# A 64-step recurrent scan beside an exact normalisation: spare matmuls, and part of the normalisation moved to VectorE

## The chip, the cores and the metric

The kernel runs on one core of one Trainium2 chip. The metric is the device time of one execution in microseconds. The engines have short names in the profile: PE is TensorE (PEld its weight loads), DVE is VectorE, ACT is ScalarE, POOL is GpSimd, SP is SyncE.

## The reference

The input x has 64 sequences of 64 positions and 128 channels. Four blocks are added to it one after another: an attention decoder that is a recurrent scan, a mixture of 16 experts, a slot attention with three iterations, and a dense mixture of 8 experts. The change lies in the first block and at the barriers behind it. The first block, for each of the 64 sequences:

```
xs = (x - mean) / sqrt(var + eps)
for each of the 64 positions t:
    stop = stop or mean(xs[t]) == 0
    logits = [xs[t], h] @ W_attn.T + b_attn          # 64 logits
    applied = softmax(logits) @ ctx                  # ctx: 64 x 128
    comb = relu([xs[t], applied] @ W_comb.T + b_comb)
    h_new = tanh(comb @ W_ih.T + b_ih + h @ W_hh.T + b_hh)
    out[t] = 0 if stop else h_new @ W_out.T + b_out
    h = h if stop else h_new
```

Whether a mean is exactly 0 depends on the last bit of the normalised values, so the kernel computes a correctly rounded quotient for the flags, beside the ordinary normalised values that the scan uses.

## The kernel before

**Preparation (0 to 69 us).** VectorE takes the statistics of the 32 tiles of x in four chunks (stats) and normalises them (normalise), TensorE turns the tiles (turn_x), ScalarE keeps them (keep_x), VectorE forms their low halves (low_x). The context goes through the second half of W_comb once for all positions: fold, lines 1638 to 1648, adds for each of eight groups of four tiles the bias by two matmuls that contract over a single row (L1642) and four products with the folded matrix (L1646). ScalarE keeps the high half in fp16 (ew_high, L1578), VectorE the low half (ew_low, L1465). Then TensorE makes the x part of the logits (L1669), to which VectorE adds b_attn (L1519). A barrier of VectorE, ScalarE and TensorE, scan_begin, ends the preparation. GpSimd waits for it too.

**The scan.** The 64 sequences are two groups of 32, and the work of a group for one step is a half step. The four engines run the same order of half steps (scan, lines 1257 to 1269): two of them ahead, a hardware loop over steps 1 to 63 with a half step of each group, two behind. In a half step of TensorE's queue (pair, lines 1686 to 1718): L1690 turns the attention weights of the other group, L1695 and L1698 multiply the combined input with W_ih, L1702 and L1704 make the logits, L1680 is the attention (32 matmuls of 4 columns), L1712 and L1718 start the sums of the next half step. VectorE's part is pair, lines 1524 to 1545: inverse of the sum of exponents (L1527), sum of the attention's halves (L1530), relu in two halves (L1531, L1533), the weights in two halves (L1537, L1538), the largest logit (L1541), the low half of h (L1545). ScalarE's part, lines 1606 to 1619, is the exponent (L1609), the weights (L1612) and three tanh (L1616, L1618, L1619).

**GpSimd beside the scan.** From the same barrier on GpSimd sums x in a fixed order (L1317 to L1329), centres it (L1331), sums the squares (L1336 to L1347), finds the square root of the variance with two corrections and its inverse, with four powers of 32 columns each (L1363, L1365 twice, L1374), and then goes over the 32 tiles in a loop (L1384 to L1403). In each turn it splits the centred tile in two halves by Veltkamp's way (L1388 to L1390 give the high half, L1391 the low one), forms the quotient and its correction, and writes the exact quotient. Then it sums the quotients (L1406 to L1414), and VectorE makes the flags of zero means (L1556), TensorE adds them up (L1721), VectorE keeps the result (L1558). GpSimd splits b_out in three bf16 parts (L1419 to L1427) behind its sums.

**Barriers.** phase_end drains an engine, raises a semaphore and waits until all four engines have done so. Stage 2 of the phases is the scan, stage 3 the output product and the router, stage 4 the choice of experts, stage 5 the dispatch, stage 6 the experts. Stage 3 opens with ScalarE's L803.

Of the kernel before, what the change touches and what calls it, by code (L numbers as in the profile page):

```python
# [48 lines left out]
VELTKAMP = 4097.0  # L49
XHAT_BOUND = 12.0  # L50
# [48 lines left out]
def program(nc, d, out):  # L99
    ctx = ExitStack()  # L100
    with ctx:
# [25 lines left out]
        xhat = R23[:, 0:NT * C].rearrange("p (j c) -> p j c", j=NT)  # L127
        xhT = R45[:, 0:NT * C].rearrange("p (t b) -> p t b", t=NS)
# [64 lines left out]
        ctxmax, scol, b_cs, splitter = (sb(n, [P, 1]) for n in ("ctxmax", "scol", "b_cs", "splitter"))  # L193
# [7 lines left out]
        brow2 = sb("brow2", [1, 2, C], F16)  # L201
        ones1 = sb("ones1", [1, P], F16)
# [9 lines left out]
        ch = ring[1][0][:, 0:C]  # L212
        absw, mB, srow, irow = (ring[2][0][:, i * C:(i + 1) * C] for i in range(4))
        onesM, absx = (ring[2][1][:, i * C:(i + 1) * C] for i in range(2))
        brow = ring[2][1][0:1, 2 * C:3 * C]
# [759 lines left out]
        def pe_rest(pe, own):  # L975
# [56 lines left out]
            phase_end(pe, 4)  # L1032
# [14 lines left out]
            phase_end(pe, 5)  # L1047
# [202 lines left out]
        psL = [bank[g][0:BG, 0:NS] for g in range(2)]  # L1250
        psT = [bank[2 + g][:, 0:BG] for g in range(2)]
# [21 lines left out]
        def _(pool):  # L1273
# [23 lines left out]
            own(pool.memset(splitter[:], VELTKAMP))  # L1297
# [12 lines left out]
            ptt, pts = pool.tensor_tensor, pool.tensor_scalar  # L1310
            pool.wait_ge(S("scan_begun"), 3)
# [20 lines left out]
            own.sync()  # L1332

# [50 lines left out]
            with pool.Fori(0, NT) as j:  # L1384
                own.loop(j, 15)
                c, q = one(cen, j), one(xhat, j)
                rh_, rl_, rlo_ = (v[:, ds(j, 1)].to_broadcast([P, C]) for v in (rh, rl, rlo))
                own.apart(ptt(cl, c, splitter[:].to_broadcast([P, C]), ALU.mult))  # L1388
                own.apart(ptt(pr, cl, c, ALU.subtract))
                own.apart(ptt(ch, cl, pr, ALU.subtract))  # L1390
# [12 lines left out]
                own.end(NT, 15)  # L1403
# [13 lines left out]
            pool.wait_ge(s_w, 16 * 7)  # L1417
            only = [ident[:, k:k + 1].to_broadcast([P, C]) for k in range(3)]
            own(pool.tensor_copy(bout3[:], ROW["b_out"]))  # L1419
            own(ptt(cl, ROW["b_out"], bout3[:], ALU.subtract))  # L1420
            own(ptt(pr2, bout3[:], only[0], ALU.mult))
            own(pool.tensor_copy(bout3[:], cl))
            own(ptt(er, cl, bout3[:], ALU.subtract))
            own(ptt(pr, bout3[:], only[1], ALU.mult))
            own(ptt(pr2, pr2, pr, ALU.add))
            own(ptt(er, er, only[2], ALU.mult))
            own(ptt(bout3[:], pr2, er, ALU.add))  # L1427
# [5 lines left out]
        def _(dve):  # L1433
# [45 lines left out]
            own.do(dve.memset(ones1[:], 1.0))  # L1479
# [3 lines left out]
            own(stt(absx, ident[:], b_cs[:], absx, ALU.mult, ALU.add))  # L1483
# [4 lines left out]
            normalise(3)  # L1488
# [6 lines left out]
            own.do(tt(W["WcaT"], W["WcaT"], irow, ALU.mult))  # L1495
            own(tt(brow, bank[7][0:1, 2 * C:3 * C], irow[0:1], ALU.mult))
            own(dve.tensor_copy(brow2[:, 0], brow))
            tt(brow2[:, 1], brow, brow2[:, 0], ALU.subtract).then_inc(S("dve_prepared"), 1)
# [11 lines left out]
            for n in range(3):  # L1510
                low_x(n + 3)
                ew_low(n)
            low_x(6)
            low_x(7)
            for n in range(3, NG):
                ew_low(n)
            for n in range(NG):
                dve.wait_ge(S("xl_ready"), n + 1)
                tt(XL[0:NB, n * 8:(n + 1) * 8, :], bank[n % 4][0:NB, :].rearrange("b (t l) -> b t l", l=NS),  # L1519
                   battn[:].unsqueeze(1).to_broadcast([NB, 8, NS]), ALU.add).then_inc(S("xl_taken"), 1)  # L1520
            scan_begin(dve)


            def pair(a, ta_, b, tb_, end, begin):
# [39 lines left out]
        def _(act):  # L1564
# [11 lines left out]
            def ew_high(n):  # L1576
                act.wait_ge(S("ew_ready"), n + 1)
# [48 lines left out]
        def _(pe):  # L1626
# [11 lines left out]
            def fold(n):  # L1638
                if n >= 3:
                    pe.wait_ge(S("ew_taken"), n - 2)  # L1640
                for k in range(2):
                    mm(bank[4 + n % 3][:], ones1[:], brow2[:, k:k + 1].to_broadcast([1, TPG, C]), start=(k == 0),  # L1642
                       stop=False, skip_group_check=True)
                for q in range(TPG):
                    j = n * TPG + q
                    last = mm(bank[4 + n % 3][:, q * C:(q + 1) * C], ctxT[:, j * P:(j + 1) * P], W["WcaT"],  # L1646
                              start=False, stop=True, skip_group_check=True)
# [4 lines left out]
            pe.transpose(bank[7][0:1, 2 * C:3 * C], COL["b_comb"], ident[:])  # L1652
# [124 lines left out]
```

## Time and profile before

| what | value |
|---|---|
| median of 3 runs | 1220.85 us (1220.32 to 1221.79) |
| the profiled execution, its time | 1220.83 us |
| its span, first to last instruction | 1219.1 us |
| mean granted TensorE clock | 0.745 |
| busy: PE, DVE, ACT, POOL | 976.5, 765.0, 587.7, 554.0 us |
| preparation, scan and normalisation | 0 to 472 us |

The page's slices are 30.5 us each; the clock line gives the granted TensorE clock in tenths of full speed, so a 5 is 1.2 GHz and a 9 nearly 2.4 GHz. Before the first record of the clock, at 62.4 us, the page shows full speed for want of a record. In a timeline the time in brackets is how long the engine had been idle, and what released it. "x2" behind a float32 matmul counts its two passes. A timeline row that covers several instructions begins with the first and lasts to the end of the last.

### The profile page before, as it was taken

The page shows a single profiled execution, that of the slowest core. Times are in us where ns is not written, and L with a number is a line of the kernel's source. Part 1 is how long each engine was busy: PE and PEld are TensorE (multiplying, and loading weights), DVE is VectorE, ACT ScalarE, POOL GpSimd, SP SyncE. Part 2 cuts the span into 40 slices and gives each one's busy share as a digit, 9 for nine tenths or more (in the row PEclk, how much of TensorE's full clock was granted, in tenths as well). Part 3 has the DMA queues.
Part 4 walks back from the last instruction along what each step waited for, and adds up shares of the span by engine and source line. Part 5 has one row for each costly group of instructions (what it writes and reads, how often), then busy time and mean ns, then how long its engine had stood idle before and what let it go on. Part 6 is the DMA issues. An engine that isn't in the chain of part 4 may idle for free.

```text
span 1219.1 us, 33650 instructions
## 1 busy us (share of the span) xinstructions
PE 976.5 (80%) x10748; PEld 767.8 (63%) x10748; DVE 765.0 (63%) x3138; ACT 587.7 (48%) x1766; POOL 554.0 (45%) x1099
## 2 busy tenths in 40 slices
PE   2989999999999913867772766657678999999998
PEld 1677777777777713743561544445466888888887
DVE  7555555555555502478779999989965555555555
ACT  5534444444444402525666878888772222222222
POOL 2079877777777764302238485674880000000000
PEclk9965555555555555559896887878758999999999
DMA  4000000000000001010400000000000000000000
GB/s 181 1 1 0 0 0 0 0 0 0 0 0 0 0 1 52 0 70 2 173 1 1 2 1 1 1 1 2 1 0 1 9 9 9 0 9 9 9 9 9
DMA packets 3880, 17.16 MB, mean 14 GB/s; under 512 B 1009, under 2 KB 1137, under 8 KB 3057
## 3 DMA queue, kind: packets, MB, share of 16 engines
q1 hardware_dynamic: 3824, 16.52, 3.5%
q8 instruction: 23, 0.38, 0.1%
q14 instruction: 33, 0.26, 0.1%
HBM read 14.42 MB, written 2.10 MB: 14 GB/s over the span
## 4 chain that ended last, share of the span: by engine, by line
PE 29%; DVE 14%; POOL 6%; ACT 3%; issue 3%; ACTq 0%; DVEq 0%; POOLq 0%; PEldq 0%
PE bank L1205 15%; PE bank L1198 9%; DVE bn L447 2%; DVE R L728 2%; POOL rs L460 1%; POOL rs L503 1%; DVE mv L451 1%; POOL ring L512 1%; DVE ring L716 1%; PE bank L1156 1%; DVE ring L601 1%; POOL ve L459 1%; PE bank L1169 1%; POOL nm L458 1%; PE bank L1125 1%
## 5 line engine op out<-in xcount | busy, mean ns | idle before, releaser
L971 ACT ACTIVATE ring<-bank 128x512 f32<-128x512 f32 x128 | 76.6, 598 | 218.4 <-PE bank L1205 212.0
L1205 PE MATMUL bank<-zT_high_,weights_halves 128*128 x512 | 166.2, 406 | 6.5 <-DVEq L314 3.3
L1680 PEld LDWEIGHTS bank<-awb,W1B 128*128 128x128 f16 x4096 | 119.0, 104 | 22.3 <-issue 21.5
L790 DVE TENSOR_TENSOR ring<-ring,bank 128x512 f32<-128x512 f32 x128 | 88.1, 688 | 70.9 <-PE bank L1205 57.3
L1680 PE MATMUL bank<-awb,W1B 128*128 128x4 f16 x4096 | 129.6, 167 | 0.4 <-DVE awb L1538 0.4
L1198 PEld LDWEIGHTS bank<-W1B,ring 128*128 128x128 f32 x1024 | 123.0, 192 | 4.7
L1198 PE MATMUL bank<-W1B,ring 128*128 128x128 f32 x1024 | 123.3, 275 | 0.0
L778 DVE SCALAR_TENSOR_TENSOR X<-bank,R,X 128x128 f32 x256 | 72.1, 344 | 64.0 <-PE bank L1198 64.0
L1205 PEld LDWEIGHTS bank<-zT_high_,weights_halves 128*128 128x128 f32 x512 | 93.1, 191 | 24.7 <-issue 7.2
L1205 PE MATMUL bank<-zT_low,weights_halves 128*128 x256 | 102.1, 399 | 0.0
L1616 ACT ACTIVATE h<-bank,b_h 128x32 f32<-128x32 f32 x128 | 36.7, 287 | 111.1 <-PE bank L1698 111.1
L1541 DVE TENSOR_REDUCE nmax<-bank 32x1 f32<-32x64 f32 x128 | 27.2, 212 | 79.6 <-PE bank L1704 79.6
L503 POOL TENSOR_TENSOR rs<-ve,mhalf 128x4 f32<-128x4 f32 x64 | 72.1, 1127 | 5.3
L1690 PE MATMUL bank<-odd_even,weight 32*64 32x32 f32 x512 | 54.2, 292 | 19.3 <-ACT weight L1612 1.6
L1169 PE MATMUL bank<-wsq,ring 128*128 128x128 f32 x192 | 35.6, 342 | 42.0 <-ACT ring L942 42.0
L1125 PE MATMUL bank<-ident,ring 128*128 128x128 f32 x224 | 44.9, 335 | 27.0 <-ACT ring L919 24.6
L1690 PEld LDWEIGHTS bank<-odd_even,weight 32*64 32x64 f32 x512 | 40.7, 199 | 36.0 <-issue 34.2
L1125 PEld LDWEIGHTS bank<-ident,ring 128*128 128x128 f32 x224 | 33.2, 174 | 47.3 <-ACT ring L919 26.9
L919 ACT ACTIVATE ring<-R,rs 128x128 f32<-128x128 f32 x192 | 61.3, 402 | 2.5 <-POOL rs L503 2.4
L447 DVE BATCH_NORM_STATS2 bn<-R 128x6 f32<-128x128 f32 x288 | 61.9, 277 | 0.8
L1169 PEld LDWEIGHTS bank<-wsq,ring 128*128 128x128 f32 x192 | 30.0, 238 | 47.7 <-ACT ring L942 47.2
L1609 ACT ACTIVATE bank<-bank,nmax 32x64 f32<-32x64 f32 x128 | 34.3, 268 | 48.5 <-DVE nmax L1541 48.5
(380 smaller groups left out, 2397.6 us busy)
## 6 DMA issues: line engine op xcount, KB each, us to landing
X<-x_dram SPq DMA_DIRECT2D x4, 512.0 KB, 5.8
R<-ctxT_dram SPq DMA_DIRECT2D x1, 2048.0 KB, 12.4
R<-ctx_tok_dram SPq DMA_DIRECT2D x1, 2048.0 KB, 7.6
R<-condb_dram SPq DMA_DIRECT2D x1, 2048.0 KB, 7.8
W1B<-wgu_dram SPq DMA_DIRECT2D x1, 2048.0 KB, 12.3
out_dram<-X SPq DMA_DIRECT2D x8, 256.0 KB, 2.0
W1B<-wgf_dram SPq DMA_DIRECT2D x1, 1024.0 KB, 4.8
W1B<-wdn_dram SPq DMA_DIRECT2D x1, 1024.0 KB, 14.9
```

Source lines behind the costliest of these rows:

```text
L447: own.do(dve.bn_stats(bn6[w][u][:, q], one(src, n * TPG + q)))
L503: root = pool.tensor_tensor(rs[0][u][:], ve[0][u][:], mhalf[:], ALU.pow)
L778: own.do(stt(one(X, j), bank[6 + e % 2][:, q * C:(q + 1) * C], one(cw, j)[:, e:e + 1], one(X, j), ALU.mult, ALU.add))
L790: tt(ring[2 + f][e % 2][:], ring[f][e % 2][:], bank[2 + f][:], ALU.mult).then_inc(S("prod"), 1)
L919: last = act.activation(dst, src, ACT.Copy, scale=rs[0][u][:, q:q + 1])
L971: act.activation(ring[f][e % 2][:], bank[f][:], ACT.Silu).then_inc(S("ffn_silu"), 1)
L1125: last = pe.transpose(bank[u][:, q * C:(q + 1) * C], src, ident[:])
L1169: last = mm(bank[4 + u][:, q * C:(q + 1) * C], ring[2][u][:, q * C:(q + 1) * C], W["w2"], start=True, stop=True)
L1198: last = mm(bank[6 + e % 2][:, q * C:(q + 1) * C], ring[2 + f][e % 2][:, q * C:(q + 1) * C], wdn[:, e * FC + f, :], start=(f == 0), stop=( ...
L1205: last = mm(ps, wgu2[w_][:, e, at:at + P], zT2[z_][:, ds(n * 512, 512)], start=(i == 0), stop=(i == 2))
L1680: last = mm(psC[g][:, 4 * p:4 * p + 4], EWp[i][:, g * (BG // 2) + p, :], awb[g][:, 2 * p:2 * p + 2, :].rearrange("p b k -> p (b k)"), star ...
L1690: last = mm(psT[b][i * NS:(i + 1) * NS], weight[b][:], odd_even[:, i], start=True, stop=True)
```

## The change

It has three parts.

1. GpSimd's normalisation. The square root and its inverse that VectorE and ScalarE made in the preparation (sdx, rsx) take the place of three powers. The high half of a centred tile is made by VectorE, as a bitwise and with a mask of the upper 20 bits, one tile per step in the steps 10 to 41 of the scan; GpSimd waits in its tile loop for it. The mask lies in PSUM. The three parts of b_out are made ahead of the scan.
2. Preparation. VectorE adds the bias of the folded context in PSUM (ew_bias), in place of the one-row matmuls; the third part of normalise moves behind the scaling of the folded matrix.
3. Matmuls whose result nobody reads (keep_awake), each 384 columns of bf16 against W_hh's first part: one per half step behind L1718, nine in each of the first two half steps, and runs of 14, 17 and 10 between the drain and the wait at the barriers that end stages 2, 4 and 5.

```diff
-        def phase_end(eng, k):
+        def phase_end(eng, k, meanwhile=None):
             eng.drain().then_inc(s_phase, 1)
+            if meanwhile:
+                meanwhile()
             eng.wait_ge(s_phase, 4 * (k - 1))
...
-            phase_end(pe, 4)
+            phase_end(pe, 4, lambda: awake(17))
...
-            phase_end(pe, 5)
+            phase_end(pe, 5, lambda: awake(10))
...
+        mask = bank[0][:, P:2 * P]
...
+            pool.nop().then_inc(S("centred"), 1)
...
-            own(ptt(std, var, half[:], ALU.pow))
+            own(pool.tensor_copy(std, sdx[:]))
             for _ in range(2):
-                own(ptt(inv, std, minus1[:], ALU.pow))
...
-                own(ptt(ta, ta, inv, ALU.mult))
+                own(ptt(ta, ta, rsx[:], ALU.mult))
...
             with pool.Fori(0, NT) as j:
-                own.loop(j, 15)
-                c, q = one(cen, j), one(xhat, j)
+                own.loop(j, 12)
+                c, ch, q = one(cen, j), one(cen_high, j), one(xhat, j)
...
-                own.apart(ptt(cl, c, splitter[:].to_broadcast([P, C]), ALU.mult))
-                own.apart(ptt(pr, cl, c, ALU.subtract))
-                own.apart(ptt(ch, cl, pr, ALU.subtract))
+                wait_apart(pool, S("high_split"), j + 1)
                 own.apart(ptt(cl, c, ch, ALU.subtract))
...
+            def ew_bias(n):
+                dve.wait_ge(S("ew_ready"), n + 1)
+                ps = bank[4 + n % 3][:].rearrange("p (j c) -> p j c", j=TPG)
+                tt(ps, ps, beside(brows), ALU.add).then_inc(S("ew_biased"), 1)
...
             stats(3)
-            normalise(3)
...
+            own.do(tt(brows, bank[7][:, 2 * C:3 * C], irow, ALU.mult))
+            normalise(3)
...
-            for n in range(3):
-                low_x(n + 3)
-                ew_low(n)
-            low_x(6)
-            low_x(7)
-            for n in range(3, NG):
-                ew_low(n)
+            ew_bias(0)
+            for n in range(NG):
+                if n + 3 < NG:
+                    low_x(n + 3)
+                if n + 1 < NG:
+                    ew_bias(n + 1)
+                ew_low(n)
...
+            tsc(mask.bitcast(U32), ident[:].bitcast(U32), 0, HIGH12, ALU.bitwise_and, ALU.bitwise_or)\
+                .then_inc(S("mask_made"), 1)
             scan_begin(dve)
...
+                if tile is not None:
+                    tt(one(cen_high, tile).bitcast(U32), one(cen, tile).bitcast(U32), mask.bitcast(U32),
+                       ALU.bitwise_and).then_inc(S("high_split"), 1)
...
-            with dve.Fori(1, NS) as t:
-                own.loop(t - 1, 4)
-                pair(0, t, 1, t - 1, True, True)
-                pair(1, t, 0, t, True, True)
-                own.end(NS - 1, 4)
+            for first, last, split in ((1, SPLIT, False), (SPLIT, SPLIT + NT, True), (SPLIT + NT, NS, False)):
+                if split:
+                    dve.wait_ge(S("mask_made"), 1)
+                    dve.wait_ge(S("centred"), 1)
+                with dve.Fori(first, last) as t:
+                    own.loop(t - first, 4)
+                    pair(0, t, 1, t - 1, True, True)
+                    pair(1, t, 0, t, True, True, t - SPLIT if split else None)
+                    own.end(last - first, 4)
...
-                for k in range(2):
-                    mm(bank[4 + n % 3][:], ones1[:], brow2[:, k:k + 1].to_broadcast([1, TPG, C]), start=(k == 0),
-                       stop=False, skip_group_check=True)
...
+            AWAKE = 1
+            spare = [bank[6 + g][:, P:4 * P] for g in range(2)]
+
+            def keep_awake(ps, n, start):
+
+                rhs = WP["WhhT"][:].rearrange("p i c -> p (i c)")[:, 0:ps.shape[1]]
+                for _ in range(n):
+                    mm(ps, WP["WhhT"][:, 0], rhs, start=start, stop=start, skip_group_check=True)
...
+                if begin and not end:
+                    keep_awake(spare[a], 6, True)
                 if begin:
                     mm(psL[a], ident[:, a * BG:(a + 1) * BG], one(XL, ta_), start=True, stop=False)
...
                     for i in range(2):
                         mm(psC[a], WP["WcxT"][:, i], x_t, start=(i == 0), stop=False, skip_group_check=True)
+                    keep_awake(spare[a], AWAKE if end else 3 * AWAKE, False)
...
-            phase_end(pe, 2)
-            pe_rest(pe, own)
+            phase_end(pe, 2, lambda: keep_awake(bank[4][:, P:4 * P], 14, True))
+            pe_rest(pe, own, lambda n: keep_awake(bank[6][:, 0:3 * P], n, True))
```

## Rows read from the trace of the kernel before

**Rows 1.** Page, part 2: granted TensorE clock in 40 slices of 30.5 us.

```profile
PEclk9965555555555555559896887878758999999999
```

**Rows 2.** Windows: us, busy us per engine (instructions), granted clock, DMA share, GB/s.

```profile
62.50:72.60 10.10, 7.65 (x135) 7.10 (x134) 5.72 (x13) 2.38 (x6) 3.48 (x9) 1.00 0.01 2
...
72.70:433.00 360.30, 338.18 (x6613) 256.54 (x6610) 194.82 (x1016) 174.14 (x763) 283.94 (x657) 0.50 0.00 0
...
472.00:522.00 50.00, 41.70 (x168) 34.34 (x168) 20.47 (x104) 22.79 (x51) 13.55 (x32) 0.50 0.09 32
```

**Rows 3.** Timeline at the stage's end: start, us, engine, line, operation, idle before.

```profile
432.07 0.19 DVE L1533 SCALAR_TENSOR_TENSOR comb<-bank,comb 128x32 f16<-128x32 f32 x1
...
467.25 0.27 POOL L1414 TENSOR_TENSOR tok<-tok,acc 128x32 f32<-128x32 f32 x1
...
468.51 0.19 DVE L1558 TENSOR_SCALAR tok<-bank 128x32 f32<-128x32 f32 x1 [0.73 <-PE bank L1721]
...
471.39 0.45 POOL L1427 TENSOR_TENSOR bout<-ring 128x128 bf16<-128x128 f32 x1
...
472.23 1.15 ACT L803 ACTIVATE ring<-R 128x512 f32<-128x512 f32 x2 [38.97 <-PEq L314]
```

**Rows 4.** Timeline of GpSimd: first sum, a power, the tile loop's first turns.

```profile
68.96 1.67 POOL L1317 TENSOR_TENSOR a<-X 128x128 f32<-128x128 f32 x4 [27.79 <-DVEq L284]
...
130.54 5.43 POOL L1365 TENSOR_TENSOR tok<-tok,minus 128x32 f32<-128x32 f32 x1
...
165.90 0.40 POOL L1388 TENSOR_TENSOR ring<-R,splitter 128x128 f32<-128x128 f32 x1 [0.27 <-POOL tok L1381]
...
174.37 0.40 POOL L1388 TENSOR_TENSOR ring<-R,splitter 128x128 f32<-128x128 f32 x1 [0.50 <-POOL R L1402]
...
176.13 0.45 POOL L1391 TENSOR_TENSOR ring<-R,ring 128x128 f32<-128x128 f32 x1 [0.15 <-POOL ring L1390]
```

**Rows 5.** Timeline of one half step of the scan, all engines.

```profile
77.37 0.42 PE L1704 MATMUL bank<-wat,h 128*32 128x64 f32 x2
...
77.72 1.01 PE L1680 MATMUL bank<-awb,W1B 128*128 128x4 f16 x32
...
77.83 0.21 DVE L1541 TENSOR_REDUCE nmax<-bank 32x1 f32<-32x64 f32 x1 [0.63 <-PE bank L1704]
...
78.73 0.27 PE L1718 MATMUL bank<-R,WcxT_parts 128*128 x2
...
78.77 0.23 DVE L1530 TENSOR_REDUCE bank<-bank 128x32 f32<-128x64 f32 x1
...
79.14 0.42 PE L1690 MATMUL bank<-odd_even,weight 32*64 32x32 f32 x4
...
79.60 0.21 PE L1698 MATMUL bank<-comb,WihT_parts 128*128 128x32 f16 x2
...
79.85 0.29 ACT L1616 ACTIVATE h<-bank,b_h 128x32 f32<-128x32 f32 x1 [0.86 <-PE bank L1698]
...
80.19 0.42 PE L1704 MATMUL bank<-wat,h 128*32 128x64 f32 x2
```

**Rows 6.** Timeline of the preparation, TensorE and VectorE.

```profile
55.85 1.03 PE L1642 MATMUL bank<-brow,ones 1*128 1x512 f16 x2
...
56.81 2.08 PE L1646 MATMUL bank<-wsq,R 128*128 128x128 f32 x8
...
59.56 0.69 DVE L1465 TENSOR_TENSOR W1B<-bank,W1B 128x512 f16<-128x512 f32 x1 [2.28 <-ACT W1B L1578]
```

**Rows 7.** Timeline of the scan's first half steps, all engines.

```profile
71.55 0.28 PE L1704 MATMUL bank<-wat,h 128*32 128x64 f32 x2
...
71.87 0.20 DVE L1541 TENSOR_REDUCE nmax<-bank 32x1 f32<-32x64 f32 x1
...
72.01 0.97 PE L1680 MATMUL bank<-awb,W1B 128*128 128x4 f16 x32 [0.19 <-DVE awb L1538]
```

**Rows 8.** One line's instructions, VectorE: count, duration ns min/median/max, first and last start.

```profile
L1545 DVE TENSOR_TENSOR h<-h x126: 168/170/477, 75.1 to 428.5; 128x32 f16<-128x32 f32 x126
```

More of the change, by code:

```diff
@@ L49 @@
 VELTKAMP = 4097.0
+SPLIT = 10
 XHAT_BOUND = 12.0
@@ L127, in program @@
         xhat = R23[:, 0:NT * C].rearrange("p (j c) -> p j c", j=NT)
+        cen_high = R23[:, NT * C:].rearrange("p (j c) -> p j c", j=NT)
         xhT = R45[:, 0:NT * C].rearrange("p (t b) -> p t b", t=NS)
@@ L192, in program @@
         sdx, rsx = sb("sdx", [P, NT]), sb("rsx", [P, NT])
-        ctxmax, scol, b_cs, splitter = (sb(n, [P, 1]) for n in ("ctxmax", "scol", "b_cs", "splitter"))
+        ctxmax, scol, b_cs = (sb(n, [P, 1]) for n in ("ctxmax", "scol", "b_cs"))
         h = [sb(f"h{g}", [P, BG]) for g in range(2)]
@@ L200, in program @@
         comb16 = [sb(f"comb16{g}", [P, 2, BG], F16) for g in range(2)]
-        brow2 = sb("brow2", [1, 2, C], F16)
-        ones1 = sb("ones1", [1, P], F16)
         comb = [sb(f"comb{g}", [P, BG]) for g in range(2)]
@@ L211, in program @@
         cl, er, pr, pr2 = (ring[0][i // 2][:, i % 2 * C:(i % 2 + 1) * C] for i in range(4))
-        ch = ring[1][0][:, 0:C]
         absw, mB, srow, irow = (ring[2][0][:, i * C:(i + 1) * C] for i in range(4))
         onesM, absx = (ring[2][1][:, i * C:(i + 1) * C] for i in range(2))
-        brow = ring[2][1][0:1, 2 * C:3 * C]
+        bdiag, brows = (ring[2][1][:, i * C:(i + 1) * C] for i in (2, 3))
         gw1, gwq, gwv, wq_rows = (a16[:].rearrange("p j i -> p (j i)")[:, i * C:(i + 1) * C] for i in range(4))
@@ L972, in act_rest, with pe_rest @@
             phase_end(act, 7)
-        def pe_rest(pe, own):
+        def pe_rest(pe, own, awake):
             mm = pe.matmul
@@ L1296, in _ @@
             own(pool.memset(minus1[:], -1.0))
-            own(pool.memset(splitter[:], VELTKAMP))
             own(pool.memset(ones3[:], 1.0))
@@ L1310, in _ @@
             ptt, pts = pool.tensor_tensor, pool.tensor_scalar
+            pool.wait_ge(s_w, 16 * 7)
+            only = [ident[:, k:k + 1].to_broadcast([P, C]) for k in range(3)]
+            own(pool.tensor_copy(bout3[:], ROW["b_out"]))
+            own(ptt(cl, ROW["b_out"], bout3[:], ALU.subtract))
+            own(ptt(pr2, bout3[:], only[0], ALU.mult))
+            own(pool.tensor_copy(bout3[:], cl))
+            own(ptt(er, cl, bout3[:], ALU.subtract))
+            own(ptt(pr, bout3[:], only[1], ALU.mult))
+            own(ptt(pr2, pr2, pr, ALU.add))
+            own(ptt(er, er, only[2], ALU.mult))
+            own(ptt(bout3[:], pr2, er, ALU.add))
             pool.wait_ge(S("scan_begun"), 3)
@@ L1402, in _ @@
                 own.apart(ptt(c, q, er, ALU.add))
-                own.end(NT, 15)
+                own.end(NT, 12)
             c4 = cen.rearrange("p j (k i) -> p i j k", k=4)
@@ L1415, in _ @@
             pool.nop().then_inc(S("quotients_summed"), 1)
[L1417 to L1427, printed above, removed]
             phase_end(pool, 2)
@@ L1478, in _ @@
             own.do(dve.memset(onesM, 1.0))
-            own.do(dve.memset(ones1[:], 1.0))
             own(tsc(absx.bitcast(U32), W["WcxT"].bitcast(U32), MAGNITUDE, None, ALU.bitwise_and))
@@ L1482, in _ @@
             own(tsc(b_cs[:].bitcast(U32), COL["b_comb"].bitcast(U32), MAGNITUDE, None, ALU.bitwise_and))
-            own(stt(absx, ident[:], b_cs[:], absx, ALU.mult, ALU.add))
+            own.do(stt(absx, ident[:], b_cs[:], absx, ALU.mult, ALU.add))
+            own(tsc(bdiag, ident[:], COL["b_comb"], None, ALU.mult))
             dve.wait_ge(s_ctx, 16)
@@ L1494, in _ @@
             own(dve.reciprocal(irow, srow))
[L1495 to L1498, printed above, removed]
+            tt(W["WcaT"], W["WcaT"], irow, ALU.mult).then_inc(S("dve_prepared"), 1)
+            own.do(tt(brows, bank[7][:, 2 * C:3 * C], irow, ALU.mult))
+            normalise(3)
             own(tt(W["WcxT"], W["WcxT"], irow, ALU.mult))
@@ L1520, in _, with pair @@
                    battn[:].unsqueeze(1).to_broadcast([NB, 8, NS]), ALU.add).then_inc(S("xl_taken"), 1)
+            dve.wait_ge(S("xl_taken"), NG)
+            tsc(mask.bitcast(U32), ident[:].bitcast(U32), 0, HIGH12, ALU.bitwise_and, ALU.bitwise_or)                .then_inc(S("mask_made"), 1)
             scan_begin(dve)
-            def pair(a, ta_, b, tb_, end, begin):
+            def pair(a, ta_, b, tb_, end, begin, tile=None):
                 if b is not None:
@@ L1576, in ew_high @@
             def ew_high(n):
-                act.wait_ge(S("ew_ready"), n + 1)
+                act.wait_ge(S("ew_biased"), n + 1)
                 act.activation(EWp[0][:, n * TPG:(n + 1) * TPG],
@@ L1646, in fold @@
                     last = mm(bank[4 + n % 3][:, q * C:(q + 1) * C], ctxT[:, j * P:(j + 1) * P], W["WcaT"],
-                              start=False, stop=True, skip_group_check=True)
+                              start=True, stop=True)
                 last.then_inc(S("ew_ready"), 1)
@@ L1651, in _ @@
             pe.wait_ge(S("dve_prepared"), 1)
-            pe.transpose(bank[7][0:1, 2 * C:3 * C], COL["b_comb"], ident[:])
+            mm(bank[7][:, 2 * C:3 * C], onesM, bdiag, start=True, stop=True)
             mm(bank[7][:, 0:C], onesM, absx, start=True, stop=False)
```

## The prediction

> **What bounds the kernel now.** I read the page's clock line first, then windows by stage, then the timelines of the stages that the change touches. The clock line [rows 1] has a long run of 5s from slice 3 to 17: the scan and the two stages behind it run at half of full speed, 1.2 GHz. The windows [rows 2] say it in numbers: at 72.7 to 433 TensorE is busy 338 of 360 us at a granted clock of 0.50, just before it was at 1.00, and it is still at 0.50 from 472 to 522.
>
> But the scan does not end its stage. Its last VectorE instruction ends at 432.26 [rows 3]; GpSimd's exact normalisation goes on to 467.52, and only then are the flags made, keep ends at 468.70, GpSimd prepares b_out's three parts until 471.84, and ScalarE opens the next stage at 472.23. So GpSimd sets the end of this stage, with 35 us over the scan, and both start at the scan's barrier, 68.96 [rows 4]. A step that shortens one of the two alone moves the end only as far as the other lets it.
>
> GpSimd's chain [rows 4]: one power costs 5.43 us (four ahead of the loop, three of which go), and a turn of the tile loop takes 174.37 - 165.90 = 8.47 us, 32 times.
>
> The scan's chain in one half step [rows 5], at the low clock: logits (L1704) at 77.37, attention (L1680) at 77.72, the sum over it (L1530) at 78.77, the second product with WihT (L1698) at 79.60, tanh at 79.85, the next logits at 80.19. That is 0.35 + 1.05 + 0.83 + 0.25 + 0.34 = 2.82 us, 126 times in the loop. Beside it runs a chain that is as long: L1541 at 77.83, exponent, inverse, weights, L1690 at 79.14, L1698.
>
> **The change, part by part.** The profiled execution took 1220.83 us with a span of 1219.1, the median of the runs is 1220.85; I work on 1220.83.
>
> *Preparation.* 16 one-row matmuls go (L1642, 1.03 us for two; start to start with the rest 56.81 - 55.85 = 0.96 us per group), so 8 x 0.96 = 7.7 us leave TensorE, which has no gap there. What is late next is VectorE: a bias addition per group of a kind with L1465, 0.69 us, and the old one, 0.69 us, are 1.4 us per group against the 2.0 us of L1646 [rows 6]; five low_x of about the same length lie among them. The first three groups are held by ScalarE, whose order keeps two copies of x between them, and those start later by the bias (0.7 us) and a later scale. Moving normalise(3) behind the scale costs the folds nothing (two turns of x follow it either way). I take 5.4 us of the 7.7; bounds 0 (ScalarE and VectorE hold all of it) and 8.5 (TensorE also gets its full clock in the folds, which are then without gaps). The mask (one instruction, about 0.3 us) is in it. The b_out parts, 471.84 - 467.52 = 4.3 us behind the flags, move to where GpSimd waits anyway, ahead of 68.96.
>
> *GpSimd in the scan.* Three powers go: 3 x (5.43 + 0.1) = 16.5 us, a copy comes, 0.3. Per tile L1388 to L1390 go: 176.13 - 174.37 = 1.76 us; a wait on a register value comes, which costs 0.15 where it stands now (the idle time before L1391) [rows 4]. 32 x 1.61 = 51.5 us, bounds 32 x 1.76 = 56 and, if each tile waits 0.5 us, 40. VectorE's halves do not hold it: the first is cut in step 10, about 63 + 10 x 5.6 = 119 at the latest, the loop starts near 145, and a step (5.2 to 5.6 us) is shorter than a turn (6.9). New end of the quotient sums: 467.52 - 5.4 - 16.2 - 51.5 = 394.4.
>
> *The clock in the scan.* At 1.00 the logits' two matmuls give L1541 its start after 71.87 - 71.55 = 0.32 us, against 77.83 - 77.37 = 0.46 at 0.50; 32 attention matmuls take 0.97 us against 1.01 [rows 5, 7]. They hardly depend on the clock. So the chain loses 0.14 + 0.05 and, by estimate, 0.04 in L1698 and its fellows: 2.59 instead of 2.82, and 126 x 0.23 = 29.0 us. Lower bound of a half step: the other chain with the same 0.14, less 0.13 for four short L1690 and 0.03, gives 2.5 (40 us); upper bound: nothing.
> The new matmul of 384 columns stands behind L1718 and ahead of L1690: 79.14 - 78.73 = 0.41 us at the low clock. Nearest row: a 512-column one takes 0.96 / 2 = 0.48 us there, so 0.36 for 384, half of that at full clock. At full clock it fits (L1690 comes by the chain through L1541); at the low one it is 0 to 0.05 late, because L1718's own two take up to 0.1. At the start nine of them stand in each of the first two half steps: +1 us at full clock beside the table load, +3 at the low one.
> Does the clock stay? It was at 1.00 on entering the scan and fell at 72.65, after the first half steps, in which TensorE had little to do; it never came back in 360 us. The change fills just those first steps and adds work to every later one. Falls elsewhere in the trace come after sparse stretches too. I hold it likelier than not that it stays, but no row shows a half step with the extra matmul, and a fall once made would hardly be mended, as rows 2 show.
> The Trainium skill (TensorE: Matmul & The Clock Gate, "Why this matters for your kernels") says that TensorE kept continuously busy gets to the full clock and only idle gaps throw it back. Rows 2 disagree: 94% busy and 0.50 throughout. By that rule a scan once warm would stay warm for sure, 2.59 us a half step; by the rows it is open.
>
> *The mask on VectorE.* One instruction in 32 half steps, 128x128, about 0.3 us (half of L1465 at most), between L1538 and L1541, where VectorE idles 0.63 us [rows 5], some 0.45 at full clock: nothing; 32 x 0.3 = 10 us if the gap were gone. L1545, which reads SBUF twice, takes 168 ns and up to 477 beside GpSimd [rows 8]: it gets caught by GpSimd's instructions. The new one reads its mask from PSUM.
> The Trainium skill (SBUF — State Buffer, "The single rule") has it that only the pair of ports that VectorE and GpSimd share makes them stop each other, as an exclusive lock. With two SBUF operands the mask would fall under it and could add up to 0.3 us to each of 32 turns; as written it doesn't.
>
> *The sum.* Scan's last VectorE instruction: 432.26 - 5.4 - 29.0 + 1.0 = 398.9, behind GpSimd's 394.4, so the scan now ends the stage. From the later of the two to ScalarE's start: (468.70 - 467.52) + (472.23 - 471.84) = 1.57. New start 400.4, gain 71.8 us.
>
> *The three barriers.* 14 matmuls behind the flags: 2.5 us at full clock, of which the first 2 lie beside ScalarE's copy, 5 at the low clock (about 3 late). The stage behind it then idles long for its first statistics, so a high clock isn't kept; gain and loss cancel. 17 and 10 at the next two fill waits for VectorE and ScalarE; they spare some low clock after 540 [rows 1]. I take -1.5 together, bounds -7 and +4. Where the clock flips later depends on its phase: 3 us either way.
>
> 1220.8 - 71.8 - 1.5 = 1147.5.
>
> **The rivals.**
> A, the clock falls at the scan's start: speaks for it that 360 us at 94% busy did not raise it and that the half step gets one matmul more and no other. Half step 2.82 + 0.035. Scan ends at 432.26 - 5.4 + 4.4 + 3 = 434.3; start at 435.8, TensorE 3 later; 1220.8 - 33.4 - 0.5 = 1187. All of the gain is then GpSimd's.
> B, it falls in the middle: between the two, 1167.
> C, GpSimd remains the bound: each turn waits for VectorE's half or for blocked ports by 0.5 us, sums end at 394.4 + 16 = 410.4, start 412.0: 1220.8 - 60.2 - 1.5 = 1159. Against it: VectorE is ahead, as above.
> D, slower than before: the clock is low and the extra matmul lies whole on the way to L1690, because it can't be streamed while L1718 is under way and L1690's weights wait behind it. 126 x 0.36 = 45 us: 432.26 - 5.4 + 45 + 3 = 474.9, start 476.4, TensorE 3 later: 1220.8 + 7.2 - 0.5 = 1227.5. It turns to a loss from (38.3 us / 126) 0.30 us per half step on. Against it: 0.41 us of room.
>
> **How the numbers follow.** Forecast 0.60, A 0.20, B 0.12, C 0.05, D 0.03. The forecast's own range is 1136 (half step 2.5, so that GpSimd's 394.4 counts, preparation 8.5, barriers -5) to 1158 (half step 2.67). The whole range goes to A: 1136 to 1189. A measurement of this kernel tells 0.2%, 2.4 us, from no change. All cases but D are faster by far: faster 0.96, same 0.01, slower 0.03.
>
> **What would show it.** Clock 1.00 through the scan, a half step of 2.59 and L1680 still near 1 us; the tile loop's turn at 6.9 us; quotient sums ending a little before the scan; the scan's barrier at 63.5; ScalarE's L803 at about 400; the stage behind at 0.50 as before. Wrong would be: the clock at 0.50 after 70 us (A), GpSimd idle ahead of each tile for VectorE's mask instruction (C), or a clock of 0.50 with half steps above 3.1 us (D).

## The result and the profile after

The changed kernel takes 1191.64 us (median of 4 runs, 1189.72 to 1192.73) against 1220.76 us before (1220.32 to 1221.79): a ratio of 0.9759, 95% interval 0.9742 to 0.9775. It is 29 us faster, where 73 us were forecast, and 1191.64 lies above the range of 1136 to 1189. The profiled execution is the one of 1192.73 us, its span is 1191.0.

From the page of the changed kernel, the granted clock in 40 slices and the group of the matmuls without a reader:

```profile
PEclk9865555555555555589896887888658999999999
...
L1689 PE MATMUL bank<-WhhT_parts 128*128 128x384 bf16 x185 | 76.9, 465 | 1.5 <-DVEq L285 1.2
```

Windows of the changed kernel (us, busy us of each engine with instructions, granted clock, DMA share, GB/s): the end of the preparation, the first half steps, the rest of the scan, the stage behind it.

```profile
52.80:61.40 8.60, 7.54 (x128) 7.40 (x127) 7.35 (x12) 0.83 (x3) 0.00 (x0) 1.00 0.01 2
61.50:69.80 8.30, 7.71 (x123) 5.17 (x123) 2.61 (x15) 3.76 (x13) 7.92 (x19) 1.00 0.00 1
69.90:438.50 368.60, 364.66 (x6669) 255.53 (x6666) 201.47 (x1039) 172.24 (x754) 241.02 (x590) 0.50 0.00 0
444.30:494.00 49.70, 41.30 (x168) 34.08 (x168) 20.25 (x103) 22.78 (x51) 13.55 (x32) 0.50 0.02 8
```

The third row answers to the second of [rows 2], and it decides the case: the clock is at 0.50 (1.2 GHz) for the whole scan once more, though TensorE is now busy 365 of 369 us. The second row shows how it got there: the first half steps, filled with the extra matmuls, were at 1.00 (2.4 GHz), and the clock fell at 69.9 us, in the first half step that has only one extra matmul; that matmul had started at 69.78, so the fall is no answer to a series of such half steps.

The timeline of one half step of the changed kernel, in which the mask instruction (L1544) stands too; it answers to [rows 5]:

```profile
302.11 0.29 ACT L1627 ACTIVATE h<-bank,b_h 128x32 f32<-128x32 f32 x1 [0.96 <-PE bank L1714]
...
303.77 0.30 ACT L1623 ACTIVATE weight<-bank,rsum 32x64 f32<-32x64 f32 x1 [0.22 <-DVE rsum L1531]
...
303.81 0.27 PE L1736 MATMUL bank<-R,WcxT_parts 128*128 x2
...
303.89 0.51 PE L1689 MATMUL bank<-WhhT_parts 128*128 128x384 bf16 x1
...
304.33 0.42 PE L1706 MATMUL bank<-odd_even,weight 32*64 32x32 f32 x4
...
304.78 0.21 PE L1714 MATMUL bank<-comb,WihT_parts 128*128 128x32 f16 x2
...
305.04 0.29 ACT L1627 ACTIVATE h<-bank,b_h 128x32 f32<-128x32 f32 x1 [0.96 <-PE bank L1714]
...
305.20 0.29 DVE L1544 TENSOR_TENSOR R<-R,bank 128x128 uint32 x1
...
305.38 0.42 PE L1722 MATMUL bank<-wat,h 128*32 128x64 f32 x2
```

From tanh to tanh (302.11 to 305.04) a half step takes 2.93 us, 0.11 more than before. The place to look at is L1706, the turn of the weights. ScalarE's L1623 has the weights ready at 304.07, but L1706 starts at 304.33, 0.56 us behind the start of L1623, because the matmul without a reader (L1689) is still under way. ScalarE's idle time ahead of tanh is 0.96 us, 0.86 in [rows 5].

The timeline of the changed kernel where the stage ends; it answers to [rows 3]:

```profile
392.36 0.27 POOL L1424 TENSOR_TENSOR tok<-tok,acc 128x32 f32<-128x32 f32 x1
...
438.53 0.19 DVE L1537 SCALAR_TENSOR_TENSOR comb<-bank,comb 128x32 f16<-128x32 f32 x1
...
439.54 0.19 DVE L1569 TENSOR_SCALAR tok<-bank 128x32 f32<-128x32 f32 x1 [0.73 <-PE bank L1740]
...
439.61 4.66 PE L1689 MATMUL bank<-WhhT_parts 128*128 128x384 bf16 x14
...
444.32 1.15 ACT L804 ACTIVATE ring<-R 128x512 f32<-128x512 f32 x2 [4.60 <-PEq L315]
...
445.10 2.08 PE L986 MATMUL bank<-wsq,ring 128*128 128x128 f32 x8
```

GpSimd has its sums at 392.63, and the scan now ends the stage 46 us behind it, at 438.72. And ScalarE's first activation of the next stage, which waited for GpSimd before, waits 4.60 us for TensorE's queue: the run of 14 stands in that queue ahead of the counts (L315) that ScalarE needs. It starts at 444.32 against 472.23 in [rows 3]. Those 27.9 us are nearly the whole gain of 29.1. The first eight products behind the run (L986) take 2.08 us, the time that eight of this kind take at the low clock [rows 6]: here the run of 14 raised no clock for them.

GpSimd's own timeline in the changed kernel, for [rows 4]: its start, and one turn of the tile loop with the next one's first instruction.

```profile
61.57 0.86 POOL L1329 TENSOR_TENSOR a<-X 128x128 f32<-128x128 f32 x2 [16.44 <-DVEq L285]
...
142.50 0.46 POOL L1401 TENSOR_TENSOR ring<-R 128x128 f32 x1 [0.45 <-POOL tok L1393]
...
149.40 0.45 POOL L1401 TENSOR_TENSOR ring<-R 128x128 f32 x1 [0.67 <-POOL R L1412]
```

### The profile page after: what moved, and what is told of

It is laid out like the page before. It is cut to its first block, busy times and chain, and to the rows that moved or that the text cites. A ratio compares the mean times of both kernels' runs of the same rounds, so it can differ in the third digit from the quotient of the medians.

```text
span 1191.0 us, 33839 instructions
## 1 busy us (share of the span) xinstructions
PE 1006.1 (84%) x10918; PEld 773.9 (65%) x10918; DVE 777.7 (65%) x3177; ACT 587.5 (49%) x1766; POOL 496.1 (42%) x1000
## 2 busy tenths in 40 slices
DMA packets 3879, 17.16 MB, mean 14 GB/s; under 512 B 1008, under 2 KB 1136, under 8 KB 3056
## 4 chain that ended last, share of the span: by engine, by line
PE 30%; DVE 14%; POOL 6%; ACT 4%; issue 3%; ACTq 0%; DVEq 0%; POOLq 0%; PEldq 0%
PE bank L1206 15%; PE bank L1199 10%; DVE bn L448 2%; DVE R L729 2%; POOL rs L461 1%; POOL rs L504 1%; DVE mv L452 1%; POOL ring L513 1%; DVE ring L717 1%; PE bank L1157 1%; POOL ve L460 1%; PE bank L1170 1%; POOL nm L459 1%; PE bank L1126 1%; PE bank L1060 1%
## 5 line engine op out<-in xcount | busy, mean ns | idle before, releaser
L1689 PE MATMUL bank<-WhhT_parts 128*128 128x384 bf16 x185 | 76.9, 465 | 1.5 <-DVEq L285 1.2
L1706 PEld LDWEIGHTS bank<-odd_even,weight 32*64 32x64 f32 x512 | 37.1, 200 | 46.1 <-issue 44.9
```

Of the source, the lines that this page charges most:

```text
L1689: mm(ps, WP["WhhT"][:, 0], rhs, start=start, stop=start, skip_group_check=True)
```

## Experiments

In all of them "spare" is a matmul without a reader. The kernels before, measured beside them, had medians of 1220.78, 1221.04 and 1220.47 us.

**No spare matmul at all.** From the changed kernel:

```diff
-                if begin and not end:
-                    keep_awake(spare[a], 6, True)
...
-                    keep_awake(spare[a], AWAKE if end else 3 * AWAKE, False)
...
-            phase_end(pe, 2, lambda: keep_awake(bank[4][:, P:4 * P], 14, True))
+            phase_end(pe, 2)
```

The runs of 17 and 10 go in the same way.

> Leaves out every matmul without a reader (the one per half step, those of the first two half steps and the three runs), and keeps the earlier preparation, VectorE's mask and GpSimd's shorter chain. Theory 1 (the spare matmul never keeps the clock and only lengthens the half step, 2.93 us against 2.82, and the run of 14 holds up the ScalarE chain by some 4.2 us): the scan goes at 0.50 with 2.82 us per half step, 126 x 0.11 = 13 us shorter, 4 us less behind it, so about 1174 us. Rival (the half step grew because VectorE makes the mask in it or because GpSimd runs beside it, not because of the spare matmul): half step stays 2.93 and the time is about 1187 us.

Measured: 1174.49 us (1172.89 to 1175.51), ratio 0.9616 (0.96 to 0.9632). Without them the changed kernel is 17 us faster. Its timeline, in the same part of a half step:

```profile
302.98 0.30 ACT L1623 ACTIVATE weight<-bank,rsum 32x64 f32<-32x64 f32 x1 [0.22 <-DVE rsum L1531]
...
303.02 0.27 PE L1734 MATMUL bank<-R,WcxT_parts 128*128 x2
...
303.43 0.43 PE L1706 MATMUL bank<-odd_even,weight 32*64 32x32 f32 x4
...
304.15 0.29 ACT L1627 ACTIVATE h<-bank,b_h 128x32 f32<-128x32 f32 x1 [0.86 <-PE bank L1714]
```

L1706 starts 0.45 us behind L1623 here and 0.56 with the spare matmul; the last VectorE write of the scan (L1537) starts at 424.65 instead of 438.53. The mask instruction and GpSimd were there in both, so they are not what lengthened the half step.

**Only the three runs left out.**

> Leaves out only the runs of 14, 17 and 10 matmuls at the three barriers and keeps the one per half step. Theory 1 (the run of 14 stands ahead of what ScalarE waits for and costs 4.2 us, the other two about nothing): 1187 us, half step 2.93. Rival (the runs raise the clock for what follows them, worth several us in the stages after the scan): 1192 us or more.

Measured: 1187.17 us (1185.52 to 1188.8), ratio 0.9726 (0.971 to 0.9742). So the spare matmuls of the half steps cost 1187.17 - 1174.49 = 12.7 us, and the three runs 4.5 us. The 12.7 hold the nine in each of the first two half steps too; a run below, in the kernel before, has the one per half step alone, and it adds 0.10 us to each.

This kernel also shows what the prediction could only estimate, a half step of the loop with one spare matmul at the full clock. Its clock fell at 70.3 us, in the second half step of the loop, so that the first one lies at the full clock (1.00 from 66.8 to 69.4):

```profile
66.79 0.29 ACT L1627 ACTIVATE h<-bank,b_h 128x32 f32<-128x32 f32 x1 [0.97 <-PE bank L1714]
...
68.36 0.32 PE L1689 MATMUL bank<-WhhT_parts 128*128 128x384 bf16 x1
...
69.43 0.29 ACT L1627 ACTIVATE h<-bank,b_h 128x32 f32<-128x32 f32 x1 [0.79 <-PE bank L1714]
```

From tanh to tanh it takes 2.64 us, against 2.93 at the low clock.

**More spare matmuls: three per half step, four in two places, twelve.** All three without the runs; the one with three has `keep_awake(spare[a], 3, False)` in the place of one. The others, with n = 2 and n = 6:

```diff
                     mm(psL[a], ident[:, a * BG:(a + 1) * BG], one(XL, ta_), start=True, stop=False)
+                    if end:
+                        keep_awake(spare[1 - a], n, False)
                     pe.wait_ge(S(f"h_ready{a}"), ta_ + 1)
...
-                    keep_awake(spare[a], AWAKE if end else 3 * AWAKE, False)
+                    keep_awake(spare[a], n, False)
```

(With n = 2 the two first half steps keep three there, nine in all; with n = 6 they have six there, twelve in all.)

> Three matmuls without a reader per half step in the place of one, all behind the last WcxT matmul, and no runs at the barriers. Theory 1 (the clock fell because one per half step is too little beside the waits of TensorE, and more of them would hold it): the clock stays at 1.00 through the scan, the half step is 2.6 to 2.75 us, the scan's last VectorE write comes 25 us or so earlier, and the time is 1155 to 1170 us. Rival (the clock falls at the start of the scan whatever stands in the half step): half step 2.93 + 2 x 0.32 = 3.6 us at clock 0.50, time about 1270 us.

> Four matmuls without a reader per half step: two behind the last WcxT matmul as now, and two between the first logits matmul and the wait for tanh; no runs at the barriers. Theory 1 (enough of them hold the clock, and both places lie in waits of TensorE of 0.34 and 0.41 us): clock 1.00, half step about 2.6 to 2.7 us, time 1150 to 1165 us. Rival (the clock falls whatever stands in the half step): half step 2.82 + 4 x 0.32 less the waits, some 3.6 us, time about 1270 us.

Measured: 1273.07 us with three (one run) and 1311.7 us with four (1311.02 to 1313.29, ratio 1.074, 1.0722 to 1.0757). With three the rival's number came (1270 forecast); with four the time is 42 us above the rival's 1270, as the waits took up less of the four than it assumed: the half step is 3.91 us, not 3.6. With three the clock fell at 68.3 us, with four at 74.4. The fall with three came ahead of the first group of three, which starts at 69.11:

```profile
67.81 0.30 PE L1722 MATMUL bank<-wat,h 128*32 128x64 f32 x2
...
69.11 1.15 PE L1689 MATMUL bank<-WhhT_parts 128*128 128x384 bf16 x3
```

So that run shows that three per half step do not bring the full clock back once it has fallen. Whether they would keep it is not shown. Four did not keep it beyond two half steps of the loop, nor bring it back. Each further spare matmul at the low clock costs about its full length: (1273.07 - 1187.17) / (126 x 2) = 0.34 us and (1311.7 - 1273.07) / 126 = 0.31 us. The timeline of the kernel with four, in the half steps before the fall:

```profile
67.79 0.30 PE L1724 MATMUL bank<-wat,h 128*32 128x64 f32 x2
68.02 0.95 PE L1696 MATMUL bank<-awb,W1B 128*128 128x4 f16 x32
...
69.02 0.49 PE L1689 MATMUL bank<-WhhT_parts 128*128 128x384 bf16 x2
69.44 0.30 PE L1706 MATMUL bank<-odd_even,weight 32*64 32x32 f32 x4
...
70.21 0.50 PE L1689 MATMUL bank<-WhhT_parts 128*128 128x384 bf16 x2
70.64 0.30 PE L1724 MATMUL bank<-wat,h 128*32 128x64 f32 x2
```

The next L1724 is at 73.56: half steps of 2.85 and 2.92 us at the full clock. That is no less than the 2.82 us of [rows 5] at the low one. Even while the clock is high, four spare matmuls take back all that it gives; with one the half step is 2.64 us.

> Twelve matmuls without a reader per half step: six behind the last WcxT matmul and six between the first logits matmul and the wait for tanh; no runs at the barriers. Theory 1 (the clock can be held if TensorE is given enough, but what it takes is longer than the waits that it fills): granted clock 1.00 through the scan, half step 2.86 + 8 x 0.16 = 4.1 us, slower than before: about 1340 us. Rival (the clock falls in the scan whatever is added): clock 0.50, half step 3.94 + 8 x 0.32 = 6.5 us, about 1635 us.

Measured: 1329.6 us (one run). The clock stays at 1.00 from 49.6 to 582.0 us, through the whole scan. Windows of this kernel and, in the second fence, of the one with four:

```profile
70.00:540.00 470.00, 469.36 (x7380) 306.32 (x7379) 181.07 (x956) 158.55 (x693) 239.34 (x586) 1.00 0.00 0
```

```profile
75.00:560.00 485.00, 480.61 (x6890) 273.10 (x6888) 200.71 (x1017) 168.73 (x739) 235.09 (x576) 0.50 0.00 0
```

TensorE counts as busy for 99.9% of the first stretch and 99.1% of the second, and the granted clocks are 1.00 and 0.50. So the clock can be held in this scan. This kernel differs from the one with four in its first two half steps too, so which of the two differences holds the clock is not separated. But the half step is then 4.07 us long (from one ScalarE read of the sum at 199.99 to the next at 204.06), 1.25 us more than without any spare matmul at the low clock.

**A spare matmul of 256 columns in the place of 384.** One per half step, added to the kernel without any:

```diff
+                    if end:
+                        keep_awake(spare[a][:, 0:2 * P], 1, False)
```

> The kernel without the runs and without the spare matmuls of the first half steps, but with one per half step of 256 columns in the place of 384. Theory 1 (TensorE's wait for the weights had 0.2 to 0.25 us in it, not 0.41: the weight turn starts 0.45 us behind ScalarE's L1623 without a spare matmul and 0.56 us with one of 384 columns, so 128 columns less at the low clock, 0.107 us, just fit): half step 2.82 as without any, 1174.5 us. Rival (a matmul put between costs a fixed 0.1 us whatever its length, for its weight load and the change of weights behind it): half step 2.93, 1187 us. Half of each: 1181 us.

Measured: 1174.68 us (1172.43 to 1175.47), the same as without. Its timeline:

```profile
305.31 0.30 ACT L1623 ACTIVATE weight<-bank,rsum 32x64 f32<-32x64 f32 x1 [0.22 <-DVE rsum L1531]
...
305.43 0.40 PE L1689 MATMUL bank<-WhhT_parts 128*128 128x256 bf16 x1
305.76 0.42 PE L1706 MATMUL bank<-odd_even,weight 32*64 32x32 f32 x4
...
306.48 0.29 ACT L1627 ACTIVATE h<-bank,b_h 128x32 f32<-128x32 f32 x1 [0.86 <-PE bank L1714]
```

L1706 is 0.45 us behind L1623 again and ScalarE idles 0.86. The cost of the spare matmul is what sticks out of the gap, not a fixed price of putting one there.

**The parts of the run at the first barrier.** The run of 14 alone; the same run behind the counts, with `awake(14)` right after `prime(pe, "y", "a_turned", "router")`; and the runs of 17 and 10 alone.

> The kernel without any other matmul without a reader, with the run of 14 at the first barrier alone. Theory 1 (ScalarE's L804 stands behind a count that TensorE gives only after its run, so that the 4.66 us of it are on the path but for the 0.5 us that the barrier took anyway): 1174.5 + 4.2 = 1178.7 us. Rival (most of the run lies beside other waits of the barrier, and the 4.5 us between the kernels with and without the three runs come from the runs of 17 and 10): 1175 to 1176 us.

> The run of 14 alone, but issued behind the three counts that TensorE gives to the other engines at the start of the next stage, so that ScalarE's L804 does not wait for it. Theory 1 (L804 starts at 426.2 us as without a run, but TensorE's own first L986 matmul still starts only after the run, and the stage is bound by that): about 1177.7 us as with the run ahead of the counts. Rival (the run delays the stage only through the counts): 1174.5 us.

> The kernel without any other matmul without a reader, with the runs of 17 and 10 at the second and third barrier alone. Theory 1 (the three runs together cost 4.5 us and the run of 14 has 3.2 of them): 1174.5 + 1.3 = 1175.8 us. Rival (they lie beside waits for other engines and cost nothing; 4.5 against 3.2 is scatter): 1174.5 us. Rival 2 (they raise the clock for what follows): 1172 us or less.

Measured: 1177.71 us (1176.66 to 1178.71) with the run ahead of the counts, 1177.4 (1176.66 to 1179.91) with it behind them, 1173.47 (1172.34 to 1179.09) with the runs of 17 and 10 alone. The run ahead of the counts:

```profile
424.79 4.66 PE L1689 MATMUL bank<-WhhT_parts 128*128 128x384 bf16 x14
...
429.51 1.15 ACT L804 ACTIVATE ring<-R 128x512 f32<-128x512 f32 x2 [4.60 <-PEq L315]
...
430.19 1.16 PE L986 MATMUL bank<-wsq,ring 128*128 128x128 f32 x8
```

The run behind the counts:

```profile
425.80 1.15 ACT L804 ACTIVATE ring<-R 128x512 f32<-128x512 f32 x2 [0.39 <-PEq L315]
...
425.90 4.66 PE L1690 MATMUL bank<-WhhT_parts 128*128 128x384 bf16 x14 [0.71 <-DVEq L278]
...
430.88 0.74 PEld L987 LDWEIGHTS bank<-wsq,ring 128*128 128x128 f32 x6 [0.30 <-issue]
```

Where the counts stand decides when ScalarE starts, 0.39 or 4.60 us after it got idle, but not the time: TensorE's first real products (L986, L987 in the second kernel) come at 430.2 and 430.9 either way, and they feed all that follows. (The second kernel's scan started 0.7 us later, 61.13 against 60.45.) The run delays ScalarE by 4.2 us and costs 3.2; in this trace the eight products behind it ran at a clock of 1.00, in 1.16 us, where the kernel without the run took 2.07. In the changed kernel they took 2.08, so the run cost its full delay there. The runs of 17 and 10 cost nothing that can be measured. Of the 4.5 us of all three that leaves 1.3 beyond the 3.2; the 0.9 us of the products may be part of it, and the rest lies within the scatter of two differences.

**GpSimd's part alone, and the preparation alone.** Each is the kernel before with only the hunks of that part. The first has VectorE's mask and its instruction in the scan, GpSimd's shorter chain and the earlier b_out parts; the second the bias by onesM and bdiag, ew_bias on VectorE and the new order there.

> The kernel before with one part of the change alone: VectorE's mask, GpSimd's shorter chain with the square roots and reciprocals of the statistics, and b_out's three parts made earlier. Preparation as before, no matmul without a reader. Theory (GpSimd was the bound and comes 70 us earlier, so that the scan is late next): the scan starts and ends as before (last VectorE write 432.3 us), ScalarE's first L803 activation starts 1.6 us behind it, at 433.8 instead of 472.2 us, and the time is 1182 us. Rival (VectorE's mask, 0.29 us in every second half step for 64 tiles, lengthens the scan by its whole 9 to 18 us): 1191 to 1200 us.

> The kernel before with the shorter preparation alone. Theory 1 (the preparation ends 7.4 us earlier, as in the changed kernel's trace, and GpSimd, which waits for the scan's start, moves with it whole): 1213.4 us. Rival (the 5.4 us of the prediction): 1215.4 us; rival 2 (GpSimd's chain is not released by the scan's start but by its own work and moves less): 1218 us or more.

Measured: 1181.5 us (1180.27 to 1182.42, ratio 0.9673, 0.9657 to 0.969) and 1213.56 us (1212.88 to 1214.24, ratio 0.9939, 0.9923 to 0.9956). So 39.5 us come from GpSimd's part and 7.5 from the preparation. The two add up to 47.0; with both, 1220.8 - 1174.5 = 46.3 were measured. In the first kernel ScalarE's L804 starts here:

```profile
434.67 1.15 ACT L804 ACTIVATE ring<-R 128x512 f32<-128x512 f32 x2 [0.39 <-PEq L315]
```

It follows the last VectorE write (L1534 there, 433.09) by 1.58 us. That write is 1.0 us later than before (432.07 in [rows 3]), of which 0.6 is the scan's later start (the first reduction of the logits at 70.07 against 69.46). What is left for 32 mask instructions of 0.29 us is 0.4 us: they are hidden.

**The spare matmul in the kernel before.**

```diff
                         mm(psC[a], WP["WcxT"][:, i], x_t, start=(i == 0), stop=False, skip_group_check=True)
+                    if end:
+                        mm(bank[6 + a][:, P:4 * P], WP["WhhT"][:, 0], WP["WhhT"][:].rearrange("p i c -> p (i c)")[:, 0:3 * P],
+                           start=False, stop=False, skip_group_check=True)
```

> The kernel before with one thing added: one matmul without a reader of 384 columns per half step behind the last WcxT matmul. Theory 1 (GpSimd sets the end of the stage there, 35 us after the scan's last VectorE write): the half step grows from 2.82 to 2.93 us, the last VectorE write comes 13 us later, at 445, and the time stays within 1 us of 1220.8. Rival (TensorE is the bound already before): 1233 us.

Measured: 1221.27 us (10 runs, 1219.23 to 1223.36), ratio 1.0007 (0.9998 to 1.0017). Its timeline at the scan's end, and ScalarE's:

```profile
443.70 0.19 DVE L1533 SCALAR_TENSOR_TENSOR comb<-bank,comb 128x32 f16<-128x32 f32 x1
...
471.75 1.15 ACT L803 ACTIVATE ring<-R 128x512 f32<-128x512 f32 x2 [26.85 <-PEq L314]
```

The scan ends 11.6 us later than in [rows 3], at 443.9, and nothing of it reaches L803, which waits for GpSimd. From the first L1533 (72.47) to the last there are 127 half steps of 2.923 us, against 2.823 before (73.51 to 432.07): 0.10 us each. The same matmul is free in this kernel and is most of the 12.7 us in the other, by which engine ends the stage.

**What the parts sum to.** 1220.8 - 39.5 (GpSimd) - 7.0 (preparation, 1181.5 to 1174.5) + 12.7 (one spare matmul per half step) + 4.5 (the runs) = 1191.5, measured 1191.64. Each of these terms is the difference of two kernels that follow one another in the sum, so that it must close; the check that it leaves is the preparation, 7.0 here and 7.5 measured alone. The kernel without any spare matmul, 1174.49 us, beats both kernels.

## Why the prediction was wrong, point by point

*What bounds the kernel.* Held. GpSimd ended the stage, as the prediction said, with 35 us over the scan; the kernel before with a slower scan kept its time, and the change to GpSimd alone gave 39.5 us.

*GpSimd in the scan.* Held to 0.2 us: 16.2 + 51.5 = 67.7 us were taken off; from its start to its sums GpSimd took 398.56 us before (68.96 to 467.52) and 331.06 after (61.57 to 392.63), 67.5 less. The turn is 149.40 - 142.50 = 6.90 us, 6.9 predicted. Of VectorE's halves it waited for 3, 1.9 us in all.

*The mask on VectorE.* Held: 0.29 us each (0.3 predicted), hidden. Beside GpSimd its 32 instructions took 286 to 290 ns, without the outliers of [rows 8]. So rival C, GpSimd as the bound, had nothing for it.

*Preparation.* The mechanism held, the term was mis-sized: 7.4 us (68.96 to 61.57) instead of 5.4, inside the bounds of 0 and 8.5. (The start of the scan scatters from kernel to kernel with the same preparation, 60.05 to 61.57 in eleven traces; the times of the runs give 7.0 and 7.5.) TensorE's timeline of the changed kernel:

```profile
43.23 1.16 PE L1654 MATMUL bank<-wsq,R 128*128 128x128 f32 x8 [1.93 <-DVE W1B L1469]
46.85 5.78 PE L1654 MATMUL bank<-wsq,R 128*128 128x128 f32 x24 [2.47 <-DVE W1B L1469]
52.56 7.77 PE L1677 MATMUL bank<-wat,R 128*64 128x64 f32 x128
```

The folds are done, and L1677 starts, at 52.56 where the kernel before started its fellow L1669 at 58.82: 6.3 us, with TensorE waiting for VectorE between the groups (the 1.93 and 2.47 us), as the prediction said. Then L1677 takes 7.77 us where L1669 took 9.29: in the window from 52.80 on the clock is 1.00. The upper bound had named that clock, for the folds; a group of eight matmuls took 1.16 us at it against 2.08 [rows 6]. It was not there for all of them: the last 24 took 5.78 us, at 0.50 in the window from 46.0 to 52.7.

*Does the clock stay?* This is the step that failed. The prediction chose "likelier than not" and took 29.0 us from it; rival A had 0.20. The clock fell at 69.9 us. The argument was that the clock had fallen in sparse half steps and that the change fills just these. Filling the first half steps did not keep the clock up in the steady ones: with nine in each of the first two it fell at 69.9 us here, at 70.3 without the runs, and at 68.3 in the kernel with three per half step, there ahead of any spare matmul of the loop. The argument was read from falls alone, with no stretch beside them that shows what holds. And one spare matmul per half step did not bring the clock back in the 368.6 us that followed. Three and four per half step did not bring it back either; with twelve from the first half step on it never fell. What decides between these is open. [Rows 2] already had the better evidence, 94% busy at 0.50 for 360 us, and the prediction named it as the case for rival A and then gave it 0.20.

The Trainium skill (TensorE: Matmul & The Clock Gate, "Why this matters for your kernels") has it that continuous work brings TensorE to its full clock. The stretch of 485 us at 99.1% busy and 0.50 disagrees more sharply than [rows 2] did.

*The price of the clock.* Nearly right. The half step at 1.00 was put at 2.59 us with the spare matmul in it; the one of the kernel without the runs took 2.64. A held clock would thus have given 126 x (2.82 - 2.64) = 22.7 us by this single half step, an estimate, where 29.0 were taken. It could not be had: the one way of holding the clock that was found, twelve spare matmuls, made the half step 4.07 us.

*The spare matmul.* Mis-sized: 0 to 0.05 us late at the low clock, 0.035 taken; measured 0.11 in the timeline and 0.10 in the kernel before with the spare matmul. The room of 0.41 us was taken from the start of L1718 to that of L1690 [rows 5], but the spare matmul starts 0.08 us into it, and L1706 starts 0.44 us behind the start of the spare matmul, not 0.36: 0.52 against 0.41. 256 columns fit exactly where 384 don't. Rival D had this mechanism at its full size, 0.36 us per half step; a good quarter of it came.

*The barriers.* Forecast -1.5 together, and "about 3 late" for the run of 14 at the low clock. The run alone costs 3.2 us, the three together 4.5, a little above the upper bound of +4. For the low clock the mechanism was right, 4.2 us late for about 3. What it was to bring in return, the high clock for the stage behind, did not come in the changed kernel, not even for the first products (2.08 us for eight); the window from 444.30 to 494.00 is at 0.50, as it was in [rows 2]. The prediction had itself said that the stage behind would not keep it.

*Rival A's own sum* was 1187, measured 1191.64. Scan end: 434.3 forecast, 438.72 measured, 4.4 late. 126 x (0.10 - 0.035) = 8.2 are the spare matmul, less 2.0 of preparation; about 2 are the first half steps, for which the rival took the low clock's +3, while the window from 61.50 to 69.80 is at 1.00, for which the prediction had +1. Behind it the run of 14 took 4.2 us of ScalarE's time where 3 were taken.

*The whole miss.* 1191.6 - 1147.5 = 44.1 us. The clock's 29.0 that did not come, 12.7 - 1.0 for the spare matmuls (the 1.0 was in the forecast), 6.0 at the barriers (+4.5 for -1.5) and -2.0 for the preparation make 44.7.

## What to carry to other kernels

Before work without a reader is put on an engine to hold its clock, measure two things apart: whether it holds the clock, and what the same work costs where the clock doesn't follow; here the second was 17 us and the first was nothing. Read the room for such an instruction from the moment its input is ready and its engine is free to the start of the next one, and try it at two lengths: 256 columns were free and 384 cost 0.10 us, 126 times. And when a change shortens the engine that ends a stage, everything that was free beside it has to be priced anew, for it was free only under that cover.

## What the runs showed of the hardware

- A busy share near 100% in the profile is no sign of the full clock: 485 us at 99.1% busy were at 0.50 throughout, 470 us at 99.9% busy at 1.00.
- Spare matmuls of 384 columns in one row start every 0.32 us at the low clock (a run of 14 in 4.66 us, one alone 0.51).
- The doubled clock shortens the half step of this chain of four engines by a tenth only. A half step with one spare matmul is 2.64 us at 1.00 and 2.93 at 0.50, and the attention's 32 matmuls take 0.95 us against 1.01.
- The half step with twelve spare matmuls at 1.00 (4.07 us) is longer than the one with four at 0.50 (3.91 us: (563.16 - 66.48) / 127, first to last L1537).
